# Graph network block: ScalarE's order of work within a round of the gated stage

### What is the reference?

```python
h = jnp.maximum(_layernorm(x, axis=-1), 0.0)
# in _L0_gnn_ref, with x = h of above:
msg = jax.nn.relu(x[src] + edge_emb)
aggr = jax.ops.segment_sum(msg, dst, num_segments=x.shape[0])
h = x + aggr
h1 = h @ w1 + b1
mu = jnp.mean(h1, axis=-1, keepdims=True)
var = jnp.mean(jnp.square(h1 - mu), axis=-1, keepdims=True)
h1 = (h1 - mu) * jax.lax.rsqrt(var + LN_EPS) * ln_g + ln_b
return jax.nn.relu(h1) @ w2 + b2
# and then
x = x + _L0_gnn_ref(h, ...)
h = jnp.maximum(_layernorm(x, axis=-1), 0.0)   # input of the second layer
```

### What does the change do?

In ScalarE's list `z_out` moves from the front to the end of a round, with lag 3 in place of 4, `h_out` (lag 1) moves from second place to the place just ahead of it, and the root now stands before both. No instruction, buffer or semaphore is added or taken away.

```diff
-                in_order(K, [(4, z_out), (1, h_out), (2, ht_out), (7, h2_out), (4, put_b2), (4, r_out), (0, root, STEPS)])
+                in_order(K, [(2, ht_out), (7, h2_out), (4, put_b2), (4, r_out), (0, root, STEPS), (1, h_out), (3, z_out)])
```

### What does the profiler show before the change?

One profiled execution on the slowest core, in us unless ns is written; L12 is line 12 of the kernel. 1 busy time (PEld: TensorE's weight loads), 2 busy tenths in 40 slices (PEclk: granted clock), 3 DMA queues, 4 the chain that ended last, 5 costly groups with the idle time before them and its releaser, 6 DMA issues. The chain is left out here.

```text
span 3043.4 us, 57819 instructions
## 1 busy us (share of the span) xinstructions
PE 2707.6 (89%) x15007; PEld 2226.3 (73%) x15009; DVE 2435.1 (80%) x8469; ACT 2334.6 (77%) x5452; POOL 1921.9 (63%) x1812
## 2 busy tenths in 40 slices
PE   5677661699999999999999699999999799999997
PEld 2344431588888888888888588888887588888886
DVE  7878860477777777777777588888888599999998
ACT  0466661488888888888888488888888488888888
POOL 7777777655555555555553566666663688888883
PEclk8888785799999999999999899999999799999999
DMA  5233331245445445455454466666664589888886
GB/s 148 79 121 123 112 124 44 91 161 167 162 159 167 161 162 166 159 164 165 160 165 140 143 206 208 201 202 201 203 205 154 181 285 286 282 285 282 284 284 215
DMA packets 315653, 548.22 MB, mean 180 GB/s; under 512 B 80377, under 2 KB 83238, under 8 KB 315201
## 3 DMA queue, kind: packets, MB, share of 16 engines
q1 hardware_dynamic: 233654, 438.90, 43.7%
q0 software_dynamic: 78400, 103.31, 12.1%
q10 hardware_dynamic: 3274, 2.32, 0.3%
HBM read 389.65 MB, written 231.70 MB: 204 GB/s over the span
## 5 line engine op out<-in xcount | busy, mean ns | idle before, releaser
L1321 POOL DMA_INDIRECT C_nb<-rows,row_of_src x392 | 506.5, 1292 | 120.3 <-issue 105.5
L1321 POOL DMA_INDIRECT B_nb<-rows,row_of_src x392 | 395.3, 1008 | 227.1 <-PE psum L1335 156.5
L1025 POOL DMA_INDIRECT mb<-rows,row_of_dst x392 | 398.9, 1018 | 128.0 <-issue 120.1
L1032 POOL DMA_INDIRECT slots_src<-entry_src,places_src x196 | 200.0, 1020 | 387.0 <-DVE places_src L1210 384.0
L1064 PE MATMUL psum<-w_sb,ht 128*128 128x256 f32 x1568 | 394.6, 381 | 0.0
L1356 PE MATMUL psum<-wt_sb,C_ht 128*128 128x256 f32 x1568 | 392.8, 380 | 0.0
L1356 PE MATMUL psum<-wt_sb,B_ht 128*128 128x256 f32 x1568 | 392.8, 380 | 0.0
L1082 PE MATMUL psum<-w_sb,r 128*128 128x256 f32 x1568 | 371.1, 380 | 3.3 <-ACT r L1125 3.3
L1082 PEld LDWEIGHTS psum<-w_sb,r 128*128 128x128 f32 x1568 | 283.0, 190 | 34.2 <-ACT r L1125 3.8
L1064 PEld LDWEIGHTS psum<-w_sb,ht 128*128 128x128 f32 x1568 | 270.4, 192 | 43.7 <-issue 0.3
L1356 PEld LDWEIGHTS psum<-wt_sb,C_ht 128*128 128x128 f32 x1568 | 267.5, 191 | 45.5
(11 more groups left out here) (234 smaller groups left out, 7152.4 us busy)
## 6 DMA issues: line engine op xcount, KB each, us to landing
xb<-in_x_dram SPq DMA_DIRECT2D x195, 256.0 KB, 2.8
x_rows<-x1b SPq DMA_DIRECT2D x195, 256.0 KB
rows<-h2b SPq DMA_DIRECT2D x195, 256.0 KB
B_hb<-rows SPq DMA_DIRECT2D x195, 256.0 KB, 4.4
rows<-B_y SPq DMA_DIRECT2D x195, 256.0 KB, 3.2
C_hb<-rows SPq DMA_DIRECT2D x195, 256.0 KB, 4.2
C_xb<-x_rows SPq DMA_DIRECT2D x195, 256.0 KB, 3.8
out_dram<-C_res SPq DMA_DIRECT2D x195, 256.0 KB, 4.4
```

The lines of the kernel that those rows point to most:

```text
L1025: pool.indirect_dma_start(out=mb[k % MR][:, j, :], out_offset=None, in_=msg_rows, in_offset=bass.IndirectOffsetOnAxis(ap=row_of[:, 2 * k + ...
L1032: pool.indirect_dma_start(out=slots, out_offset=bass.IndirectOffsetOnAxis(ap=places[:, n:n + 1], axis=0), in_=entry[:, n, :], in_offset=No ...
L1321: pool.indirect_dma_start(out=nb[k % R][:, j, 0:D], out_offset=None, in_=table, in_offset=bass.IndirectOffsetOnAxis(ap=row_of[:, 2 * k + j ...
```

### How fast was the old version?

| | us |
|---|---|
| median of 3 runs (lowest to highest) | 3043.68 (3041.69 to 3047.65) |
| the profiled execution | 3045.25 |
| its span | 3043.4 |
| PE busy, whole span | 2707.6 (89%) |
| DVE busy, whole span | 2435.1 (80%) |
| ACT busy, whole span | 2334.6 (77%) |
| first and last start of `h` in the gated stage | 557.4 and 1667.7 |
| PE, DVE and ACT busy from 1100 to 1300 | 197.37, 156.43, 178.24 of 200 |
| granted TensorE clock from 1100 to 1300 | 1.00 |

### Faster or slower?

Slower: a run takes 2.3% more time than it did.

The changed kernel takes 3113.77 us, the median of 4 runs (3113.27 to 3115.51), against 3042.88 us before (4 runs). The ratio is 1.0231, with a 95% interval of 1.0213 to 1.0249: slower, by about 71 us.

What follows compares the result with a forecast made beforehand. A ring from h through TensorE's round, r and root back to h was to bind: 0.05 + 3.87 + 0.1 + 0.90 + 0.2 + 1.08 = 6.20 us, 0.51 over 5.69; 193 rounds add 98 us, giving 3142 us, range 3100 to 3180.

Steps and rivals of the forecast that it cites:

- The chain: Gated stage: h, TensorE's loads to the transposes of z, r, root, back to h; 6.20 us a round against 5.69.
- The term that was mis-sized: On TensorE, from the round's first weight load to the end of the transposes of z: 3.87 us.
- the two hand-over times that were estimates: Between ScalarE and TensorE: h to first weight load about 0.05 us, end of z's transposes to r about 0.1 us.
- The clock: On TensorE: if the gaps also cost granted clock, the time gets longer than 3142 us; no size given.
- The other side: Gated stage: next pair's h ready in time, round falls to TensorE's 5.38 us, about 2983 us; chance of faster 0.04.
- TensorE's floor: TensorE's work in a round of the gated stage without its 0.31 us wait for ht: 5.38 us.

### Why was the prediction right, and where a size was off?

The prediction was that the reordering makes the kernel slower, by 98 us to 3142 us, with a range of 3100 to 3180. Measured were 3113.77 us, 71 us more than before.

**The main cause.** In the kernel before, h of pair k + 1 was written ahead of ht of pair k, so TensorE had nearly a round for the transposes of h and the message sums. The new list puts h behind the root. That hides ScalarE's wait of 0.62 us for the factors, but it also makes h a whole round later: it now stands directly before z and then the ht of the same pair. TensorE can't start before this h, and ScalarE can't pass ht before TensorE's sums and can't pass r before the transposes of z. The round went from 5.69 to 6.05 us, with 0.80 us of waiting before ht and 0.79 us of waiting of TensorE's weight loads for h. With h's lead given back and z still last, the kernel took 3043.14 us, a ratio of 0.9999 to before (0.9990 to 1.0009). In that kernel the wait of 0.62 us for the factors is back, ahead of h. With the lead kept, z last and h2 between the root and z, so that this wait stays hidden, it took 2998.33 us. So neither z at the end of the round nor the hidden wait makes the changed kernel slow: the lost lead does.

**The chain was the right one.** It was forecast to run from h through TensorE's program order, from the transposes of h to the transposes of z, which takes in the sums and the products with w2, then through r and the root back to h. When the transposes of z were put ahead of the products on TensorE, the changed kernel fell from 3113.77 to 3078.79 us (forecast 3081): no more than that, as the branch through ht, only 0.17 us a round shorter, then sets the round. When h was put behind z, the round at full clock rose to 7.68 us (forecast 7.70). The whole kernel then took 3595.66 us and not the 3434 us forecast, as every other round fell to the lower clock and took 9.36 us. So two edits at two places of the chain moved the round at full clock by what the chain says, and the clock came on top in the second. The Trainium skill (TensorE: Matmul & The Clock Gate, "Step-by-step: what each phase is for") states why the products count in it at all: weight loads may be pulled ahead, while the matmuls stay in program order. By that rule the ready products with w2 can't use the 0.79 us in which the transposes of h are held up, and the trace of the changed kernel agrees: the products start at 1205.68, once the last of the sums has started, though the r that they read was finished at 1203.07, before TensorE began the round at 1204.29.

**The term that was mis-sized.** The prediction took 3.87 us from TensorE's first weight load of the round to the end of the transposes of z, from the trace before. It measured 3.72 us (1204.29 to 1208.01). 0.15 us in 195 rounds is 29 us, and the miss was 28 us. In the busy stream before, the first weight load stood at 1505.17 and its matmul only at 1505.38:

```profile
1505.38 0.27 PE L1051 MATMUL psum<-ident,h 128*128 128x128 f32 x1
```

The load ran 0.21 us ahead, while the products with w1 were still going on. After a wait, in the changed kernel, load and matmul both start at 1204.29, and the first transpose takes 0.33 us in place of 0.27 us. So the old interval contained 0.21 us that belonged to the work before it, of which 0.06 us came back in the first transpose: 0.15 us too much. The other terms held, the two hand-over times that were estimates among them: h to the load 0.06 us (forecast 0.05), transposes to r 0.09 (0.1), r to root 0.92 (0.90), root to h 0.18 (0.2), h 1.08 (1.08).

**The clock.** That the new gaps might cost granted clock was left open. They didn't: it is 1.00 from 1100 to 1300 in both kernels, though TensorE's weight loads waited 0.79 us and its matmuls 0.39 us in each round of the changed one.

**The other side.** The strongest way to a faster kernel was that TensorE keeps its slack, with 5.38 us a round and 2983 us. The idea that the wait is worth hiding was sound: with h2 as the filler instead of h, and h keeping its lead, the kernel took 2998.33 us, a ratio of 0.9847 (0.9831 to 0.9864). But TensorE's floor was put too low by subtracting the whole wait of the weight loads, 0.31 us. The round fell to 5.45 us only. Matmul starts show what that wait cost: from the start of the transposes of z to the start of the next matmul it took 0.67 us in the kernel before (1502.75 to 1503.42) and 0.44 us in the faster one (1204.60 to 1205.04), so 0.23 us a round and 45 us in all. The Trainium skill (Perfetto Trace Analysis, "Tensor Engine Instruction (MATMUL, LD_WEIGHTS)") says that the end of a matmul in the profile is computed, not observed. The trace of the faster kernel fits that: the transposes are shown as 0.60 us long, while the next matmul starts 0.44 us after their start.

### What carries over to other kernels?

A list of pipeline bodies is a ring: write it out across the turn of the round before judging a move. A body that moves behind the cut keeps its lag number but is a round later for everyone who waits for it. Fill a stall with work that nobody waits for soon (here h2, whose readers were a store and later rounds), not with the body that feeds the other engine's next step. On TensorE, take durations from start to start of matmuls; an interval that began with a weight load in a full stream was 0.15 us too long here for a start after a wait.

### What did the runs show of the hardware beyond expectation?

With h last in ScalarE's round, right ahead of the ht that depends on it, TensorE was idle for 2.42 us on its weight-load side (2.02 us on its matmul side) once per round, and was otherwise at work. The granted clock then fell in every other round: 0.54 from 1213.20 to 1216.95, 1.00 in the stretches around it, 0.90 as a mean from 700 to 1500. Those rounds took 9.36 us in place of 7.68 us, which made 3595.66 us of the 3434 us that the chain alone gives. The same idle time stood ahead of both kinds of round: matmuls resumed at 1212.40 and the clock fell 0.8 us later, and they resumed at 1221.76 after as long a wait and the clock stayed at 1.00 to 1226.10. So one such gap by itself doesn't decide. The changed kernel, whose weight loads wait 0.79 us a round and its matmuls 0.39 us, kept a clock of 1.00. What decides between them isn't shown here.
